# A graph attention layer reworked: one sweep of groups under the gather, softmax by prefix scans along sorted edges

**Profile.** The page is one execution under the profiler, slowest core; times in us unless marked ns, Lnnn a source line. Parts: engine busy times, 40 slices in busy tenths (PEclk is TensorE's granted clock), DMA queues, the critical chain, the costliest instruction groups (busy, mean ns, idle before and its releaser), DMA issues.

```text
span 2914.5 us, 33127 instructions
## 1 busy us (share of the span) xinstructions
PE 1182.6 (41%) x8854; PEld 1033.6 (35%) x8854; DVE 1241.9 (43%) x3829; ACT 295.9 (10%) x865; POOL 1728.7 (59%) x1975
## 2 busy tenths in 40 slices
PE   2445444352332323633333333364477733232333
PEld 2434444232322323333232332253376423232323
DVE  3222222251111111667767677686688721111114
ACT  1000000010000000322232220000000400000000
POOL 4777777527777776077777774502511057777772
PEclk9666666676665666866666665555599876566665
DMA  3212111121211121344444443203354821121121
GB/s 87 53 52 53 53 52 52 36 59 52 53 52 52 52 53 46 106 139 133 124 147 124 138 133 112 100 0 115 124 189 158 231 83 52 52 53 52 52 52 42
DMA packets 143789, 245.68 MB, mean 84 GB/s; under 512 B 32379, under 2 KB 101003, under 8 KB 137355
## 3 DMA queue, kind: packets, MB, share of 16 engines
q0 software_dynamic: 53248, 110.01, 14.7%
q1 hardware_dynamic: 87269, 133.62, 14.0%
q10 hardware_dynamic: 3238, 1.66, 0.2%
HBM read 191.49 MB, written 53.68 MB: 84 GB/s over the span
## 4 chain that ended last, share of the span: by engine, by line
POOL 52%; issue 22%; DVE 10%; PE 9%; DMA 4%; POOLq 1%; ACT 1%; DVEq 1%; SPq 1%; ACTq 0%
POOL ring L313 49%; PE psum L328 3%; DVE onehot L1472 3%; DVE hot L1422 3%; DMA ring<-table,idx_stage 1%; POOL pick_sum L1109 1%; PE psum L548 1%; DMA kept_rows<-ring 1%; POOL pick_sum L1111 1%; PE psum L1281 1%; PE psum L544 1%; POOL pick_sum L1108 1%; PE psum L542 1%; DVE xn L618 1%; POOL pick_sum L1112 1%
## 5 line engine op out<-in xcount | busy, mean ns | idle before, releaser
L313 POOL DMA_INDIRECT ring<-table,idx_stage x1248 | 1184.4, 949 | 620.1 <-issue 374.1
L389 DVE TENSOR_TENSOR acc<-acc,psum 128x256 f32 x75 | 31.6, 421 | 1162.7 <-PE psum L328 1162.7
L313 POOL DMA_INDIRECT ring<-in_x,idx_stage x416 | 398.0, 957 | 161.2 <-issue 125.3
L328 PE MATMUL psum<-onehot,ring 128*128 128x128 f32 x2550 | 465.2, 367 | 0.0
L328 PEld LDWEIGHTS psum<-onehot,ring 128*128 128x128 f32 x2550 | 450.9, 279 | 17.0 <-issue 17.0
L325 PE MATMUL psum<-zeros 1*128 1x256 bf16 x75 | 27.5, 366 | 956.9 <-DMA ring<-table,idx_stage 741.6
L325 PEld LDWEIGHTS psum<-zeros 1*128 1x128 bf16 x75 | 7.4, 99 | 967.9 <-issue 967.9
L1233 PE MATMUL psum<-onehot,ones 128*128 128x128 f32 x850 | 154.5, 366 | 135.6 <-ACT onehot L1186 135.6
L1233 PEld LDWEIGHTS psum<-onehot,ones 128*128 128x128 f32 x850 | 150.5, 279 | 137.2 <-issue 137.2
L349 DVE TENSOR_TENSOR onehot<-psum,key_stage 128x2176 f32<-128x2176 f32 x75 | 181.9, 2425 | 10.3
L1328 DVE SCALAR_TENSOR_TENSOR acc<-acc,kk_stage,psum 128x128 f32<-128x128 int16 x425 | 116.1, 343 | 108.9 <-PE psum L1233 108.6
(11 more groups left out here) (245 smaller groups left out, 1563.8 us busy)
## 6 DMA issues: line engine op xcount, KB each, us to landing
kept_rows<-ring SPq DMA_DIRECT2D x25, 1122.0 KB, 5.3
ring<-kept_rows SPq DMA_DIRECT2D x25, 1122.0 KB, 5.0
acc<-dst_rows SPq DMA_DIRECT2D x50, 544.0 KB, 3.7
ring<-table,idx_stage POOLq DMA_INDIRECT x1248
acc<-pair_rows SPq DMA_DIRECT2D x25, 544.0 KB, 6.2
table<-tb SPq DMA_DIRECT2D x25, 512.0 KB, 2.9
ring<-in_x,idx_stage POOLq DMA_INDIRECT x416
table<-tb SPq DMA_DIRECT2D x25, 264.0 KB, 3.4
```

The costliest lines, as they stand in the source:

```text
L313: pool.indirect_dma_start(ring[:, h, k, 0:ps.width], None, ps.table, bass.IndirectOffsetOnAxis(ap=idx_stage[:, h, k:k + 1], axis=0)).then_ ...
L328: mm = nc.tensor.matmul(bank[b][0:width, OFF[k]:OFF[k] + P], a_, b_, start=False, stop=(k == TB - 1), skip_group_check=True)
```

**Starting point.**

- median of 3 runs: 2916.43 us (2915.52 to 2916.74)
- the profiled execution, its own time: 2916.32 us
- its span in the trace: 2914.5 us
- busy: GpSimd, VectorE, TensorE, ScalarE: 1728.7, 1241.9, 1182.6, 295.9 us
- mean granted TensorE clock: 0.653 of full speed
- indirect gathers: layer 1, layers 2 to 4: 416 (957 ns each), 1248 (949 ns each)

**Reference program.**

```python
def _gat_relation(x, src, dst, rel_mask, W, b, a_src, a_dst, n):
    h = x @ W
    s_score = h @ a_src
    d_score = h @ a_dst
    e_logit = jax.nn.leaky_relu(s_score[src] + d_score[dst], SLOPE)
    e_logit = jnp.where(rel_mask, e_logit, -jnp.inf)
    sl_logit = jax.nn.leaky_relu(s_score + d_score, SLOPE)
    seg = jnp.concatenate([dst, jnp.arange(n, dtype=dst.dtype)])
    logits = jnp.concatenate([e_logit, sl_logit])
    m = jax.ops.segment_max(logits, seg, num_segments=n)
    p = jnp.exp(logits - m[seg])
    denom = jax.ops.segment_sum(p, seg, num_segments=n)
    feats = jnp.concatenate([h[src], h], axis=0)
    num = jax.ops.segment_sum(p[:, None] * feats, seg, num_segments=n)
    return num / denom[:, None] + b
...
out = x @ W_self + b_self
for r in range(N_REL):
    out = out + _gat_relation(x, src, dst, edge_type == r, W_rel[r], b_rel[r], att_src[r], att_dst[r], n)
```

**Patch.** The five sweeps of the attention become one. With three ring slots, each group is finished while the next ones are gathered: its slots' logits, edge by relation, are turned so that 68 rows (17 slots x 4 relations) lie on partitions with 256 neighbouring edges along them; prefix scans in both directions give each run of equal destinations its maximum and, after the exponential, its sum; the shares are turned back and go into the one-hots of the weighted sum. The store to HBM, the reload and the sweeps for maxima, denominators and shares go. A second set of matmuls (`mask_f` against the one-hots) sums the shares, for the self term. If the edges are not sorted, or a run is longer than the halo of 64, a general way is taken in a second pass; its code also runs in the first pass, one trip of each loop. Two preparations, the fourth layer's weights among them, move ahead of the second layer. VectorE now adds the sums to `acc`, where GpSimd did. The core of the diff:

```diff
...
+        def attend_pool(pool):
+            Q, _, _ = load_trips(pool)
+
+            def group(q, n, h, use, tiles):
+                pool.wait_ge(staged3[h], q * SLOT_USES[h] + use + 1)
+                pool.sem_inc(pool_go, 1)
+                for k in tiles:
+                    pool.indirect_dma_start(
+                        ring[:, h, k, 0:GW], None, A2.table,
+                        bass.IndirectOffsetOnAxis(ap=idx_stage[:, h, k:k + 1], axis=0)).then_inc(gathered3[h], 16)
+            with pool.Fori(0, Q) as q:
+                group(q, 0, 0, 0, range(LEAD, TB))
+                groups(pool, lambda n, h, use, before, last: group(q, n, h, use, range(TB - TRAIL if last else TB)))
...
+            def rows_of(q, g, slot):
+                c = q * NB + g
+                nc.scalar.copy(mask_f, rel_mask[:, bass.ds(g * TB, TB), :])
+                act.wait_ge(same_set, c + 1 + START)
+                nc.scalar.activation(cut, same, ACT.Identity, bias=low_bias[0:RW, :], scale=-LOW).then_inc(masks_set, 1)
+                act.wait_ge(rows_less, c + 1)
+                nc.scalar.activation(p_row, p_row, ACT.Exp)
+                nc.scalar.activation(q_row, q_row, ACT.Exp).then_inc(rows_exped, 1)
+                first = act.snap(c * T_)
+                with act.Fori(0, T_) as t:
+                    act.wait_ge(w_asums, first + t + 1)
+                    act.wait_ge(asum_turned, first + t + START)
+                    nc.scalar.copy(asum_row, bank[2][0:R2, 0:PAIR]).then_inc(asum_out, 1)
+                if isinstance(g, int) and g + 3 >= NB:
+                    return
+                act.wait_ge(w_sums, c * T_ + T_ + START)
+                act.wait_ge(s_kept, c + 1 + START)
+                stage_slot(g + 3, slot)
+
...
+            def pick_mm(hot, used, first_node, taken_, steps, at):
+                for w in range(2):
+                    pe.wait_ge(hot[w], at + 1 + START)
+                    if w == 0:
+                        pe.wait_ge(taken_, at * steps + START)
+                        nc.tensor.matmul(bank[5][:, 0:TB * PW2], zeros16[:, 0:P], zeros16[:, 0:TB * PW2], start=True, stop=False, skip_group_check=True)
                     for k in range(TB):
...
+                        mm = nc.tensor.matmul(bank[5][:, k * PW2:(k + 1) * PW2], hotT[:, w, k * P:(k + 1) * P],
+                                              target16[:, bass.ds(first_node + w, 1), :, :, :].rearrange("p o a t r -> p (o a t r)"),
+                                              start=False, stop=(w == 1 and k == TB - 1), skip_group_check=True)
+                    mm.then_inc(used[w], 1)
...
+            def turn_in(q, g):
+                c = q * NB + g
+                pe.wait_ge(staged_rows, c + 1)
+                for i in range(3):
+                    nc.tensor.transpose(bank[0][0:RW, i * P:(i + 1) * P], z_stage[:, i * R2:i * R2 + RW], ident[:, :])
+                    nc.tensor.transpose(bank[1][0:RW, i * P:(i + 1) * P], top_stage[:, i * R2:i * R2 + RW], ident[:, :])
+                nc.tensor.transpose(bank[1][0:RW, 3 * P:4 * P], self_stage[:, R2:R2 + RW], ident[:, :]).then_inc(turned_rows, 1)
+
+            def turn_back(q, g):
+                pe.wait_ge(shares_set, q * NB + g + 1)
+                nc.tensor.transpose(bank[3][:, 0:RW], share_row, ident[0:RW, 0:RW]).then_inc(shares_back, 1)
+
+            def sums(q, g, h):
+                c = q * NB + g
+                first = pe.snap(c * T_)
+                with pe.Fori(0, T_) as t:
+                    at = first + t
+                    pe.wait_ge(masks_set, c + 1)
+                    pe.wait_ge(acc_added, at + q + 1 + START)
+                    nc.tensor.matmul(bank[7][:, 0:PAIR], zeros16[:, 0:P], zeros16[:, 0:PAIR], start=True, stop=False, skip_group_check=True)
+                    for i, (lo_, hi_) in enumerate(CHUNKS):
+                        pe.wait_ge(w_hot, at * len(CHUNKS) + (i + 1))
+                        for k in range(lo_, hi_):
+                            mm = nc.tensor.matmul(bank[7][:, OFF[k]:OFF[k] + P], ring[:, h, k, 0:F], onehot[:, k, :], start=False, stop=(k == TB - 1), skip_group_check=True)
+                    mm.then_inc(w_sums, 1)
+                    pe.wait_ge(asum_out, at + START)
+                    nc.tensor.matmul(bank[2][:, 0:PAIR], zeros16[:, 0:P], zeros16[:, 0:PAIR], start=True, stop=False, skip_group_check=True)
+                    for k in range(TB):
+                        mm = nc.tensor.matmul(bank[2][0:R2, OFF[k]:OFF[k] + P], mask_f[:, k, :], onehot[:, k, :], start=False, stop=(k == TB - 1), skip_group_check=True)
+                    mm.then_inc(w_asums, 1)
...
+            def hot_rows(hot, used, at, loaded, loads, first_node):
+                dve.wait_ge(loaded, loads)
+                for w in range(2):
+                    dve.wait_ge(used[w], at + START)
+                    al.tensor_scalar(hotT[:, w, :], rows16, node_of[:, bass.ds(first_node + w, 1)], None, ALU.is_equal).then_inc(hot[w], 1)
+
+            def masked_pick(g):
+                mask = rel_mask[:, bass.ds(g * TB, TB), :].rearrange("p k (a r) -> p k a r", a=1).to_broadcast([P, TB, 6, R2])
+                return al.tensor_tensor(picked[:, :].rearrange("p (k a r) -> p k a r", k=TB, r=R2),
+                                        bank[5][:, 0:TB * PW2].rearrange("p (k a r) -> p k a r", k=TB, r=R2), mask, ALU.mult)
...
+                def all_pairs(base, chain, into, join):
...
+                            keys = pair_key[:, bass.ds(j, 1), :].rearrange("p o (k e) -> p (o k) e", e=1).to_broadcast([P, TB, P])
+                            if join == ALU.max:
+                                mc.link(al.tensor_tensor(g_tmp, keyrow, keys, ALU.not_equal))
+                                mc.link(al.scalar_tensor_tensor(g_tmp, g_tmp, 3 * LOW, valrow, ALU.mult, ALU.add))
+                            else:
+                                mc.link(al.tensor_tensor(g_tmp, keyrow, keys, ALU.is_equal))
+                                mc.link(al.tensor_tensor(g_tmp, g_tmp, valrow, ALU.mult))
+                            mc.link(al.tensor_reduce(g_red, g_tmp, AX, join))
...
+            def take_pick(q, j):
+                at = q * NB + j
+                dve.wait_ge(pick_used[1], at + 1 + START)
+                masked_pick(j).then_inc(pick_out, 1)
+                dve.wait_ge(pick_out, at * 2 + 1 + START)
+                al.tensor_reduce(ds_edge[:, bass.ds(j * TB + 1, TB), :], picked_terms, AX, ALU.add).then_inc(pick_out, 1)
+
+            def logits(q, n, h, use):
+                dve.wait_ge(gathered3[h], slot_gathered_by(h, use, q))
+                dve.wait_ge(pick_out, (q * NB + n) * 2 + 2 + START)
+                zc = Chain(dve, z_chain, 2)
+                zc.begin(q * NB + n)
+                got = z_edge[:, bass.ds(n * TB + 1, TB)]
+                zc.link(al.tensor_tensor(got, ring[:, h, :, F], ds_edge[:, bass.ds(n * TB + 1, TB), 0], ALU.add))
+                zc.did(al.scalar_tensor_tensor(got, got, SLOPE, got, ALU.mult, ALU.max))
...
+            def stage_rows(q, g):
+                c = q * NB + g
+                dve.wait_ge(codes_in, (c + 1) * 16)
+                al.tensor_tensor(same, codes[:, 1:2 * P + 1], codes[:, 0:2 * P], ALU.is_equal).then_inc(same_set, 1)
+                low = rel_low[:, bass.ds(g * TB, TB + 2), :]
+                z3 = z_stage.rearrange("p (k r) -> p k r", r=R2)
+                s3 = self_stage.rearrange("p (k r) -> p k r", r=R2)
+                dve.wait_ge(z_chain, (q * NB + seen_by(g)) * 2 + 2 + START)
+                tc = Chain(dve, stage_chain, 2)
+                tc.begin(c)
+                tc.did(al.tensor_tensor(z3, low, z_edge[:, bass.ds(g * TB, TB + 2)].rearrange("p (k o) -> p k o", o=1).to_broadcast([P, TB + 2, R2]), ALU.add))
+                tc.link(al.scalar_tensor_tensor(s3, low, 1.0 / 3.0, ds_edge[:, bass.ds(g * TB, TB + 2), 1:2].to_broadcast([P, TB + 2, R2]), ALU.mult, ALU.add))
+                al.tensor_tensor(top_stage, z_stage, self_stage, ALU.max).then_inc(staged_rows, 1)
+
+            z_rows = bank[0][0:RW, P - HALO:2 * P + HALO]
+            top_rows = bank[1][0:RW, P - HALO:2 * P + HALO]
+            self_rows = bank[1][0:RW, 3 * P:4 * P]
+            mid = slice(HALO, HALO + P)
+
+            def maxima(q, g):
+                c = q * NB + g
+                rc = Chain(dve, r_chain, R_STEPS)
+                rc.begin(c)
+                dve.wait_ge(turned_rows, c + 1)
+                dve.wait_ge(masks_set, c + 1)
+                rc.did(al.tensor_tensor_scan(up_row, cut, top_rows, LOW, ALU.add, ALU.max))
+                rc.link(al.tensor_tensor_scan(down_row[:, 2 * P - 2::-1], top_rows[:, 2 * P - 1:0:-1], cut[:, 2 * P - 1:0:-1], LOW, ALU.max, ALU.add))
+                rc.link(al.tensor_tensor(up_row, up_row, down_row, ALU.max))
+                rc.did(al.tensor_tensor(p_row, z_rows, up_row, ALU.subtract))
```

(222 more changed lines are left out.)

764 lines of the change are left out of this document (291 added, 473 removed).

**Forecast.** The slower of gather and one group's chain was to bound the attention: 1230 + 40 + 25 x 25.5 + 5 = about 1912 us instead of 2255, 343 less. Predicted 2575 us, 8 times in 10 within 2500 to 2690.

**Effect.** Run time went down by 11.0%.

The changed kernel takes 2596.05 us (median of 4 runs, 2590.58 to 2599.27) against 2915.97 us for the kernel before (4 runs): a ratio of 0.8902, 95% interval 0.8886 to 0.8919. The profiled execution's span is 2597.5 us.

A forecast was written before the change was run, and what follows sets the result against it.

The forecast's parts named there:

- the sweeps that followed the attention's gather: In the attention, some 500 us follow the gather while GpSimd gathers nothing; the change puts all of that under the gather.
- The time outside the attention stays, and the preparations moved ahead of the second layer hide there: Tails and other layers stay; the moved preparations, about 20 us of VectorE, hide under the second layer's gather almost wholly.
- The gather keeps its pace of 21 us per group under the work: In the attention, the gather is not slowed by the work under it: 21 us per group before, 22 in the estimate.
- The 22 us of the last layer: Evidence for the gather's pace: the last layer, which only sums under its gather, shows 382 gathers in 500 us.
- The slower of two things, gather or one group's chain, sets the end, and the chain is the longer one at 25.5 us per group: In the attention, the longer of gather and one group's chain sets the end; 25.5 us per group, between 22 and 29.
- the sums of shares: In each attention group, 17 TensorE matmuls after the one-hots, 5.1 us at the price of the weighted sums.
- The next group's transposes on TensorE wait behind the sums of shares, which adds 5 to 6 us to the chain: TensorE works in order, so the next transposes queue while VectorE waits for them: 5 to 6 us more per group.
- the one-hots, 6.1 us as mean times count: VectorE's one-hots in each attention group, priced at 17 x 360 ns = 6.1 us.
- a group's sums: TensorE's sums in each attention group, priced at 17 x 300 ns = 5.1 us.
- pick weights: TensorE's pick weights in each attention group, priced at 34 x 105 ns = 3.6 us.
- The general way's one trip: Some 40 steps before the attention's first group, guessed at 40 us, under the gather of the first three groups.
- The strongest way to the other side: Hand-overs between four engines make a group take 45 us; stage 1165 us, kernel about 3060; chance of slower 0.05.

**Why the prediction was right, and which step of it was not.**

2575 us were predicted, 2500 to 2690, and 2596 us measured. The main cause of the gain is the one predicted: the sweeps that followed the attention's gather (501 us, in which GpSimd gathered nothing) went under it. The attention took 1025 us before and 706 us after; these 319 us are the whole gain: 501 us less, 129 us more for a gather that was held up, and 53 us of work left after it. The gain needs the overlap: with only two of the three ring slots in use, and everything else as changed, no gather runs under a group's work and the kernel took 3190 us, more than before the change. But it needs the lighter work too. VectorE's busy time in the attention fell from 740 to 392 us, and 740 us is by itself more than the 706 that the stage now takes; no run separates the two. That the forecast came within 21 us of the measured time was in part luck: the pace per group was nearly right for a wrong reason, as shown below.

Point by point:

- *The time outside the attention stays, and the preparations moved ahead of the second layer hide there*: right. The attention's first gather starts 2 us later than before (1232 against 1230 us), and the tail and the fourth layer are as they were (92 us, and 521 against 523 us).
- *The gather keeps its pace of 21 us per group under the work*: wrong. Its 416 DMAs took 653 us instead of 524; GpSimd waited 125.3 us for ring slots. (The 22 us of the last layer were read from a window that ran past its gather's end; 416 DMAs in 521 us make 21.3 per group.)
- *The slower of two things, gather or one group's chain, sets the end, and the chain is the longer one at 25.5 us per group*: the number was nearly right (26.3 us measured), and that was luck; the reason was the step that failed. With the gather cut to one DMA per group the chain took 22.2 us per group, and a gather that nothing holds up takes 21.3. Neither is 26. A body, that is one group's work from its logits to its sums, needs its own group and the neighbour's in the ring (the scans reach 64 edges into the neighbours), so three slots let only one gather run ahead, and body, hand-over of the slot, gather and landing add up to a loop of 53 us for two groups. The runs show this loop. Handing the slot on some 4 us earlier (before the sums of shares, 3.8 us, and their copy), which touches nothing in a group's chain, took 41 us off the kernel. Taking a 5 us wait out of the chain took off 59 us, about half of the 124 us that the wait had cost VectorE. Both together took off 97 us and brought the group to 22.2 us, near the gather's own pace. With two slots in use each group took 52.1 us, the whole loop.
- *The next group's transposes on TensorE wait behind the sums of shares, which adds 5 to 6 us to the chain*: not there. VectorE waited only 16.7 us in all for the transposes, and with the rows' load moved ahead and the slot handed on early, where no wait for the rows can hide it, 28.4 us, 1.1 per group. The sums of shares (3.8 us on TensorE, where 5.1 were priced) cost time in another way: the slot was handed on only after them, though they don't read it.
- *Not priced*: the load of the destination rows, 124.4 us of VectorE's waits. SyncE issues it behind the codes' load, which waits for a step of the same body; a look at the order in SyncE's loop would have shown it.
- *Overpriced*: the one-hots, 6.1 us as mean times count, 4.5 us as busy time per group. The trace before had it: 120.1 us busy for 417 one-hots is 4.9 us per group, and likewise 4.7 us for a group's sums and 1.1 us for its pick weights, where 5.1 and 3.6 were priced; the sums then took 6.1. What was overpriced, the 5 to 6 us for the transposes above all, made up for the 5 us of the rows' load that was missing and for the ring. The terms as listed, VectorE's with the transposes' wait, come to 24 or 25 us; how TensorE's were counted into the 25.5 is not said.
- *The general way's one trip (the code for unsorted edges, which runs once in any case), guessed at 40 us*: about right. VectorE's steps of it run from 1232.6 to 1271.0 us, 38 us. What was left out are the picks of the first two groups behind it, which take until 1280.5. The stage's end came at 1936 us instead of 1912: 12 of the 24 us from this later start (1281.5 us for the second group's logits, with which the loop begins, instead of 1270), and 12 from the 25 groups, which took 26.2 us each to the end of the sums (654.5 us) instead of 25.5 and 5 more at the end. A run without the trip was not made, so what it costs the kernel, with the gather filling the ring meanwhile, stays open; so does a fourth slot, which was not tried.

The strongest way to the other side (45 us per group by hand-overs) did not happen, but the change was closer to it than the prediction knew: one slot less gives 52.

**What to carry to other kernels.**

Count the ring slots that a step holds at once before taking the longer of load and work as the pace: with n slots, of which the work holds k, n - k + 1 groups share one round of work, hand-over, load and landing, and the pace is the longest of that round's share, the load and the work. Here the work holds two: three slots took 52.6 us for two groups and two slots 52.1 us for one; other counts were not run. When the loader waits for slots and the consumer waits for the loader in the same stage, look at the chain for the round, and first at what delays the hand-over of a slot without using it. In a queue that issues its loads in order, a load with an early condition should not stand behind one with a late condition; here moving one such load took 59 us off.

**What the runs showed of the hardware that was not expected.**

A prefix scan costs about twice a plain operation per element. In the changed kernel's trace a scan of 256 elements takes 678 ns and one of 192 takes 548, so 130 ns for 64 elements, 2.0 ns each; a plain tensor operation takes 423 ns for 256 elements and 290 for 128, 1.0 ns each. The Trainium skill's page "DVE: opcode table, instruction layouts, handler registers and perf-mode slots" (Datapath and trigger behaviour) says that the built-in scan "runs at half throughput"; the trace agrees. The reciprocal of 128 elements, at 951 ns, cost more than any of the four scans. The groups, from the attention of the changed kernel (busy us, mean ns | idle):

```profile
L1491 DVE RECIPROCAL tb<-tb 68x128 f32<-68x128 f32 x25 | 23.8, 951 | 0.8
L1477 DVE TENSOR_TENSOR_SCAN tb<-tb,psum 68x256 f32<-68x256 f32 x25 | 17.0, 678 | 16.9 <-PE psum L1278 16.7
...
L1487 DVE TENSOR_TENSOR_SCAN tb<-tb 68x192 f32<-68x192 f32 x25 | 13.7, 548 | 1.4 <-ACT tb L1212 1.4
...
L1479 DVE TENSOR_TENSOR tb<-tb 68x256 f32<-68x256 f32 x25 | 10.6, 423 | 0.9
...
L1489 DVE TENSOR_TENSOR tb<-tb 68x128 f32<-68x128 f32 x25 | 7.3, 290 | 0.9
```

The indirect gathers hardly slowed under VectorE's work: 972 ns each in the changed attention, against 955 in the attention before; in the changed kernel's other layers they took 954 in the first and 946 in the second and fourth. That is 7 of the 129 us by which the gather became longer; the rest is waiting for slots (125.3 us, where it was 2.7).
